# Spreading the rows of C over the partitions: DMA broadcasts from DRAM in place of PE matmuls and ScalarE copies

## The chip, the cores and the metric

One Trainium2 chip, all 8 cores. Core c works on batch c // 4 and owns one block of 128 of its 512 tokens; the first two stages (mixer and cross-attention) are computed whole on each core of a batch, the last stage (attention with experts) for its own block. There is no exchange between cores. The metric is the device time of the slowest core, in microseconds (us), as the median of the runs.

## The reference, cut to what matters

A decoder layer: x is [2, 512, 128], and three sublayers follow each other, each with a residual and a LayerNorm: a state-space mixer, cross-attention with 16 heads over 77 context tokens, and attention with experts. The change lies in the mixer:

```
dbc = u @ W_x                                    # u: 256 channels, dbc: 64 + 16 + 16 columns
dt_raw, Bm, Cm = dbc[:64], dbc[64:80], dbc[80:96]
delta = clip(softplus(dt_raw @ W_dt + b_dt), 0.001, 0.1)
h = exp(delta * A) * h + delta * u * Bm          # 16 states n for each channel, step by step in time
y = sum over n of h[n] * Cm[n]  +  u * D
out = y * silu(res) @ W_out
```

Cm has one row of 512 numbers for each of the 16 states, and every channel is multiplied by the same row.

## The kernel before, in words

Channels lie on the partitions (256 channels are two groups h of 128), time along the free axis. Time is cut into two halves of 256 steps, the 16 states into 8 pairs; one pair in one half is a unit, and 16 units u = 0 to 15 run one after another, first all of half 0, then of half 1. One tile of a unit holds 2 states x 2 channel groups x 256 steps, 1024 columns (1028 with a column in front of each segment, which carries the state over).

What one unit does, by engine, with the lines of the kernel:
- PE, `spread_b` (L488): a matmul with a selecting matrix copies the two rows of B to all 128 partitions in PSUM; `spread_c` (L502) does the same with the two rows of C. Both read `bc_parts`, in which each float32 row stands as three bfloat16 parts that add up to it.
- ScalarE, `decays` (L1285): four exponentials. `c_take` (L1297): copies C's spread rows from PSUM to `c_rep` in SBUF, three buffers in turn (the third is the tile `xT`). `carry` (L1290): takes a unit's last states to the second half.
- VectorE, `scan_input` (L924): delta * u times B out of PSUM. `scan` (L945): the recurrence along time.
- GpSimd, `products` (L1458): the states times `c_rep`.
- PE, `add_states` (L514): adds the products up in PSUM.

Each engine works off its own instructions in the order written, and semaphores join them. `spread_b` is issued three units ahead and `spread_c` two; VectorE issues the input of unit u ahead of the scan of unit u - 1. Product u waits for scan u, for `c_rep` u, and for the sum of unit u - 2; scan u waits for product u - 2, whose states it overwrites. Between units VectorE does other work of the second half: `cap(1)` (L864, L867), `take_bc(1)` (L855 to L858) at u = 3, `step_sizes(1)` (L883, L885) at u = 6. `take_bc` makes `bc_parts` out of PSUM in four operations, each of which waits for the one before.

SyncE issues the DMAs on one queue in the order written: all inputs and weights first (L346 to L364), then three small broadcasts of the attention mask from SBUF to SBUF (L370), then nothing until the result is stored (L375).

After the scans VectorE goes on with cross-attention (L1050 onward), whose scores PE computes from L603.

Of the kernel before, what the change touches and what calls it, by code (L numbers as in the profile page):

```python
# [44 lines left out]
E = 8  # L45
NEG = 1.0e9
LN_EPS = 1e-5
DT_MIN, DT_MAX = 0.001, 0.1
# [55 lines left out]
def decoder_layer(nc, a, out):  # L104
    with ExitStack() as ctx:
# [62 lines left out]
        dt_raw = sb("dt_raw", [DTR, HALVES, TH])  # L168
        bc_rest = sb("bc_rest", [64, TH])
        bc_parts = sb("bc_parts", [96, HALVES, TH], BF16)  # L170
# [125 lines left out]

        def c_bank(u):
            return 2 if u % 2 == 0 else 4

        def out_bank(hf):  # L300
# [8 lines left out]
        def spread_bank(g):  # L309
# [12 lines left out]
            "dtraw_ready", "bc_ready", "wdt_psum", "e_ready", "ecap_ready", "w_ready", "back_ready", "logsum_ready", "log_ready",  # L322
            "delta_ready", "fills_ready", "warm_ready", "sel_ready", "diag_ready", "nega_ready", "third_ready", "b_psum", "c_psum",
            "dbu_done", "decay_ready", "scan_done", "carry_done", "crep_ready", "prod_done", "sum_done", "g_ready",
            "wout_psum", "dve_chain", "var_ready", "rstd_ready", "resid_ready", "x1_ready", "x1T_psum", "x1T_ready", "q_psum", "qT_ready",
# [8 lines left out]
            "n2_ready", "n2T_psum", "n2T_ready", "n2sq_ready", "hx_ready", "h_psum", "inter_ready", "down_psum",  # L334
            "x3_ready", "stored", "expa_ready")}

        block = ctx.enter_context(nc.Block())

        @block.sync
        def _(sp):  # L340
# [38 lines left out]
        def _(pe):  # L379
# [111 lines left out]

            def spread_c(u):

                hf, m = divmod(u, PAIRS)
                if u >= 2:

                    pe.wait_ge(s["crep_ready"], u - 1)
                elif u == 1:

                    pe.wait_ge(s["kv_ready"], 2)  # L500
                for i in range(2):
                    mm = pe.matmul(ps[:, c_bank(u), TH * i:TH * (i + 1)], sel32[:, NS + 2 * m + i, :], bc_parts[:, hf, :],  # L502
                                   start=True, stop=True)
                mm.then_inc(s["c_psum"], 1)

            def add_states(u):
# [54 lines left out]

            pe.wait_ge(s["e_ready"], HV)
            spread_c(0)
            spread_b(1)
            spread_c(1)
            warm_up(60, SPARE)
            spread_b(2)
            for u in range(UNITS):
                if u == PAIRS + 5:
                    x1_transposes(0)  # L570
                if u + 3 < UNITS:
                    spread_b(u + 3)
# [12 lines left out]
                if u < UNITS - 3:  # L585
                    add_states(u)


            def x_scores(i):
                hf, k = divmod(i, KH)  # L590
                if i >= 2:

                    pe.wait_ge(s["xpT_ready"], i - 1)
                    fill(f"S{i}", x_bank(i))
                else:

                    pe.wait_ge(s["dbu_done"], UNITS)
                    pe.wait_ge(s["crep_ready"], UNITS)
# [229 lines left out]
        def _(dve):  # L828
# [23 lines left out]
            def take_bc(hf):  # L852

                bc = ps[DTR:96, dbc_bank(hf), 0:TH]
                link(dve.tensor_copy(bc_parts[0:32, hf, :], bc))  # L855
                link(dve.tensor_tensor(bc_rest[32:64, :], bc, bc_parts[0:32, hf, :], ALU.subtract))
                link(dve.tensor_copy(bc_parts[32:64, hf, :], bc_rest[32:64, :]))
                dve.tensor_tensor(bc_parts[64:96, hf, :], bc_rest[32:64, :], bc_parts[32:64, hf, :],  # L858
                                  ALU.subtract).then_inc(s["bc_ready"], 1)
# [379 lines left out]
        def _(act):  # L1239
# [51 lines left out]

            def c_take(u):
                act.wait_ge(s["c_psum"], u + 1)
                if u >= 3:

                    act.wait_ge(s["prod_done"], u - 2)
# [12 lines left out]
            for u in range(UNITS):  # L1309
                act.wait_ge(s["delta_ready"], u // PAIRS + 1)  # L1310
                if u >= 3:

                    act.wait_ge(s["scan_done"], u - 2)
                decays(u)
                if u == UNITS - 1:
                    x1T_take(0)
                c_take(u)
                if 0 <= u - 2 < PAIRS:
                    act.wait_ge(s["scan_done"], u - 1)
                    carry(u - 2)  # L1320
                if u == 3:
                    dt_log(1)
# [91 lines left out]
        def _(pool):  # L1414
# [36 lines left out]
            def products(u):  # L1451

                pool.wait_ge(s["scan_done"], u + 1)
                pool.wait_ge(s["crep_ready"], u + 1)
                if 2 <= u < UNITS - 1:

                    pool.wait_ge(s["sum_done"], u - 1)
                pool.tensor_tensor(products_of[u].rearrange("p (n h) t -> p n h t", n=2),  # L1458
                                   states[:, u % 2, :, 1:].rearrange("p (n h) t -> p n h t", n=2),
                                   c_rep[u % 3].unsqueeze(2).to_broadcast([P, 2, HV, TH]),  # L1460
                                   ALU.mult).then_inc(s["prod_done"], 1)
# [116 lines left out]
```

## Time and profile before

| | |
|---|---|
| Runs, median | 204.21 us (203.39, 204.21, 205.73) |
| Profiled execution: span of the slowest core (core 6) | 201.4 us |
| Spans of the other cores | 196.6 to 200.2 us |
| PE, PEld busy | 158.3, 102.2 us |
| VectorE, ScalarE, GpSimd busy | 141.0, 67.1, 75.0 us |
| DMA queue: packets, MB | 9506, 5.68 |
| The 16 scans, first start to last end | 29.4 to 105.4 us |

PE is the array's matmuls, PEld its weight loads, DVE is VectorE, ACT ScalarE, POOL GpSimd, SPq the queue on which SyncE issues DMAs. Busy time is counted over the whole span, from an instruction's start to its end. The profiled execution's time is known by its span alone; the runs' median lies 2.8 us above it, their lowest 2.0 us.

### The profile page before, as it was taken

To read this page: it belongs to the slowest core of one execution; us is meant where nothing else is said; L and a number is where in the kernel's file an instruction comes from. 1 tells how busy PE (TensorE), PEld (TensorE's weight loads), DVE (VectorE), ACT (ScalarE), POOL (GpSimd) and SP (SyncE) were. 2 spreads that over 40 slices of the span, in tenths; PEclk is the share of its full clock that TensorE was granted. 3 is DMA by queue.
4 is the path that set the end of the run, shared out by engine and by line. 5 is a ranking of instruction groups with operands and counts; after the bars stand their busy time and mean duration, and the time that the engine had idled before them with its cause. 6 is when DMAs were issued, how large, how long until landed. Compare 5 with 4: busy or idle time off the path is not lost.

```text
span 201.4 us, 2254 instructions; the slowest of 8 cores (196.6 to 201.4 us)
## 1 busy us (share of the span) xinstructions
PE 158.3 (79%) x788; PEld 102.2 (51%) x788; DVE 141.0 (70%) x221; ACT 67.1 (33%) x147; POOL 75.0 (37%) x63
## 2 busy tenths in 40 slices
PE   7897864654739744995789787999889999998970
PEld 6686652222314222572235374658646787956560
DVE  0336899999999999999999962274662725412364
ACT  2122758562143655364010262026201013033120
POOL 3029734492992555554447010014124800000131
PEclk9999995799675999699669997599965599999996
DMA  2998920000000000000000000000000000000000
GB/s 89 257 233 214 265 59 0 0 3 0 0 3 0 0 0 0 0 0 0 2 3 0 0 0 0 0 0 3 0 2 0 0 3 0 0 3 0 0 0 13
DMA packets 9516, 5.81 MB, mean 29 GB/s; under 512 B 840, under 2 KB 9173, under 8 KB 9506
## 3 DMA queue, kind: packets, MB, share of 16 engines
q1 hardware_dynamic: 9506, 5.68, 10.6%
q8 instruction: 6, 0.10, 0.2%
q14 instruction: 4, 0.03, 0.0%
HBM read 5.60 MB, written 0.07 MB: 28 GB/s over the span
## 4 chain that ended last, share of the span: by engine, by line
PE 37%; DVE 22%; issue 17%; POOL 8%; ACT 6%; DMA 4%; SPq 3%; POOLq 0%; DVEq 0%; ACTq 0%
DVE states L945 6%; POOL prod L1458 5%; PE ps L630 5%; PE ps L711 5%; PE ps L514 4%; DMA x_wv<-in_L_xattn_Wv 4%; PE ps L718 4%; DVE d_bu L924 2%; PE ps L390 2%; PE ps L603 2%; ACT decay L1285 2%; PE ps L614 2%; POOL soft L1513 2%; PE ps L702 2%; DVE xp L1058 1%
## 5 line engine op out<-in xcount | busy, mean ns | idle before, releaser
L514 PE MATMUL ps<-prod,const 128*128 128x512 f32 x60 | 37.0, 752 | 20.3 <-POOL prod L1458 20.3
L1458 POOL TENSOR_TENSOR prod<-states,c_rep 128x1024 f32<-128x1024 f32 x10 | 23.8, 2383 | 28.3 <-DVE states L945 23.6
L945 DVE TENSOR_TENSOR_SCAN states<-decay,d_bu 128x1028 f32<-128x1028 f32 x11 | 30.0, 2727 | 0.0
L514 PEld LDWEIGHTS ps<-prod,const 128*128 128x128 f32 x60 | 12.5, 228 | 34.0 <-POOL prod L1458 21.3
L1469 POOL TENSOR_TENSOR rstd<-var_eps,minus_half 128x2 f32<-128x2 f32 (+1 forms) x6 | 3.9, 654 | 63.5 <-DVE var_eps L977 63.4
L1285 ACT ACTIVATE decay<-delta,neg_a 128x256 f32<-128x256 f32 x44 | 18.6, 497 | 3.0 <-DVE delta L883 3.0
L924 DVE TENSOR_TENSOR d_bu<-du,ps 128x1024 f32<-128x1024 f32 x16 | 19.2, 1201 | 0.1
L1458 POOL TENSOR_TENSOR prod<-states,xT 128x1024 f32<-128x1024 f32 x5 | 13.0, 2598 | 8.0 <-DVE states L945 8.0
L390 PE MATMUL ps<-pick_bf,ident_bf 128*128 128x512 bf16 x51 | 15.2, 418 | 0.0
L603 PE MATMUL ps<-k_diag,qT 128*128 128x512 f32 (+1 forms) x24 | 14.0, 675 | 1.1 <-ACT qT L1305 1.1
L945 DVE TENSOR_TENSOR_SCAN states<-early,d_bu 128x1028 f32<-128x1028 f32 x5 | 14.7, 2941 | 0.0
L1297 ACT ACTIVATE c_rep<-ps 128x512 f32<-128x512 f32 x11 | 6.5, 593 | 22.0 <-PE ps L502 22.0
L1328 ACT ACTIVATE xp<-xp 128x1232 f32<-128x1232 f32 x4 | 4.9, 1230 | 24.4 <-DVE xp L1058 24.4
L630 PEld LDWEIGHTS ps<-v_diag,soft 128*128 128x128 f32 (+1 forms) x80 | 9.9, 202 | 1.8 <-ACT soft L1341 1.6
L488 PEld LDWEIGHTS ps<-bc_parts,sel 96*128 96x128 bf16 x32 | 3.3, 110 | 14.5 <-issue 14.3
L488 PE MATMUL ps<-bc_parts,sel 96*128 96x256 bf16 x32 | 7.0, 303 | 4.6 <-DVE d_bu L924 4.6
L630 PE MATMUL ps<-v_diag,soft 128*128 128x27 f32 (+1 forms) x80 | 10.1, 279 | 0.6 <-ACT soft L1341 0.5
L711 PE MATMUL ps<-prod,w_k 128*128 128x256 f32 x32 | 10.3, 452 | 0.0
L718 PEld LDWEIGHTS ps<-w_v,prod 128*128 128x128 f32 x64 | 9.3, 209 | 0.5
L718 PE MATMUL ps<-w_v,prod 128*128 128x128 f32 x64 | 9.3, 293 | 0.0
L1165 DVE TENSOR_TENSOR prod<-nT,ps 128x512 f32<-128x512 f32 x8 | 5.4, 683 | 5.1 <-PE ps L702 5.1
L1051 DVE TENSOR_REDUCE xs_max<-ps 128x16 f32<-128x1232 f32 x3 | 4.3, 1437 | 6.7 <-PE ps L604 6.7
(223 smaller groups left out, 296.7 us busy)
## 6 DMA issues: line engine op xcount, KB each, us to landing
w<-in_L_ffn_w SPq DMA_DIRECT2D x2, 512.0 KB, 7.5
early<-in_L_attn_conv_k SPq DMA_DIRECT2D x1, 512.0 KB, 5.2
w_k<-in_L_ffn_k_proj SPq DMA_DIRECT2D x1, 512.0 KB, 7.7
w_v<-in_L_ffn_v_proj SPq DMA_DIRECT2D x1, 512.0 KB, 9.9
w_q<-in_L_ffn_q_proj SPq DMA_DIRECT2D x1, 512.0 KB, 8.5
w_o<-in_L_ffn_o_proj SPq DMA_DIRECT2D x1, 512.0 KB, 7.4
xp<-in_consts SPq DMA_DIRECT2D x1, 385.0 KB
const<-in_consts SPq DMA_DIRECT2D x1, 258.0 KB, 8.1
```

The costliest lines, as they stand in the source:

```text
L390: pe.matmul(bank(at), ident_bf[:], pick_bf[:].rearrange("p k t -> p (k t)"), start=True, stop=True)
L488: mm = pe.matmul(ps[:, u % 2, TH * i:TH * (i + 1)], sel32[:, 2 * m + i, :], bc_parts[:, hf, :], start=True, stop=True)
L514: mm = pe.matmul(bank(y_bank(hf)), ident, products_of[u][:, HV * i:HV * (i + 1), :], start=(m == 0 and i == 0), stop=(m == PAIRS - 1 and i ...
L603: pe.matmul(ps[:, at, 0:w], qT[:, hf, P * k:P * k + P], k_diag[:, c:c + w], start=True, stop=False)
L630: mm = pe.matmul(ps[:, XAV, HD1 * h0:HD1 * (h0 + HC)], xpT[i % 2][0:rows, j, :], v_diag[0:rows, j, :], start=(j == 0), stop=True, skip_gro ...
L711: mk = pe.matmul(ps[:, K_BANKS[hf], 0:TH], w_k[:, e, :], xe[:, g % 4, i, :], start=(e == 0), stop=(e == E - 1), skip_group_check=True)
L718: mv_ = pe.matmul(ps[:, V_BANKS[hf], P * k:P * (k + 1)], xe[:, g % 4, i, P * k:P * k + P], w_v[:, e, :], start=(e == 0 and k == 0), stop=( ...
L924: dve.tensor_tensor(d_bu[:, m, :, 1:].rearrange("p (n h) t -> p n h t", n=2), du[:, hf].unsqueeze(1).to_broadcast([P, 2, HV, TH]), halves_ ...
L945: dve.tensor_tensor_scan(states[:, u % 2].rearrange("p q t -> p (q t)"), decay[u % 3].rearrange("p q t -> p (q t)"), d_bu[:, m].rearrange( ...
L1285: act.activation(decay[u % 3][:, q, 1:], delta[:, hf, h, :], ACT.Exp, scale=neg_a[:, h, n:n + 1]).then_inc(s["decay_ready"], 1)
L1297: act.activation(c_rep[u % 3].rearrange("p n t -> p (n t)"), bank(c_bank(u)), ACT.Copy).then_inc(s["crep_ready"], 1)
L1458: pool.tensor_tensor(products_of[u].rearrange("p (n h) t -> p n h t", n=2), states[:, u % 2, :, 1:].rearrange("p (n h) t -> p n h t", n=2) ...
```

## The change

A tensor `c_rows` in DRAM is added. `take_bc` first copies all 32 rows of B and C from PSUM to a new SBUF tile `bc_rows`, and makes `bc_parts` from that tile. SyncE stores the 16 rows of C of one half to `c_rows`, waits for the store, and then issues one transfer per unit that reads that unit's two rows (2 KB) and writes them to all 128 partitions of `c_rep` (256 KB). From unit 3 on a transfer waits for the product that used its buffer last. The products wait for the transfer. `spread_c` and `c_take` are gone, and so are the waits on them.

```diff
+            def spread_c(u):
+                hf, m = divmod(u, PAIRS)
+                if u >= C_BUFS:
+                    sp.wait_ge(s["prod_done"], u - C_BUFS + 1)
+                sp.dma_start(c_rep[u % C_BUFS], a["c_rows"][hf:hf + 1, 2 * m:2 * m + 2, :].to_broadcast([P, 2, TH])
+                             ).then_inc(c_landed[u % C_BUFS], 16)
+            def store_c(hf):
+                sp.wait_ge(s["bcrows_ready"], hf + 1)
+                sp.dma_start(a["c_rows"][hf], bc_rows[DTR + NS:96, hf, :]).then_inc(s[f"c_stored{hf}"], 16)
+            store_c(0)
+            sp.wait_ge(s["c_stored0"], 16)
+            for u in range(C_BUFS):
+                spread_c(u)
             sp.wait_ge(s["masksmall_ready"], 1)
...
+            for u in range(C_BUFS, HALVES * PAIRS):
+                if u == PAIRS:
+                    store_c(1)
+                    sp.wait_ge(s["c_stored1"], 16)
+                spread_c(u)
...
-            spread_c(0)
             spread_b(1)
-            spread_c(1)
...
-                if u + 2 < UNITS:
-                    spread_c(u + 2)
...
-                bc = ps[DTR:96, dbc_bank(hf), 0:TH]
+                bc = bc_rows[DTR:96, hf, :]
+                ins = dve.tensor_copy(bc, ps[DTR:96, dbc_bank(hf), 0:TH])
+                ins.then_inc(s["bcrows_ready"], 1)
+                dve.wait_ge(s["bcrows_ready"], hf + 1)
                 link(dve.tensor_copy(bc_parts[0:32, hf, :], bc))
-                link(dve.tensor_tensor(bc_rest[32:64, :], bc, bc_parts[0:32, hf, :], ALU.subtract))
+                link(dve.tensor_tensor(bc_rest[64:96, :], bc, bc_parts[0:32, hf, :], ALU.subtract))
...
-                act.activation(c_rep[u % 3].rearrange("p n t -> p (n t)"), bank(c_bank(u)), ACT.Copy).then_inc(s["crep_ready"], 1)
...
-                c_take(u)
...
-                pool.wait_ge(s["crep_ready"], u + 1)
+                pool.wait_ge(c_landed[u % C_BUFS], 16 * (u // C_BUFS + 1))
```

## Rows read from the trace of the kernel before

**Rows 1.** The page's part 1: engine, busy us (share of the span), instructions.
```profile
PE 158.3 (79%) x788; PEld 102.2 (51%) x788; DVE 141.0 (70%) x221; ACT 67.1 (33%) x147; POOL 75.0 (37%) x63
```

**Rows 2.** Groups by line, VectorE, 28 to 110 us: busy, mean ns | idle before.
```profile
L945 DVE TENSOR_TENSOR_SCAN states<-decay,d_bu 128x1028 f32<-128x1028 f32 x11 | 30.0, 2727 | 0.0
L924 DVE TENSOR_TENSOR d_bu<-du,ps 128x1024 f32<-128x1024 f32 x16 | 19.2, 1201 | 0.1
```

**Rows 3.** Timeline, VectorE and GpSimd: start, duration us, instruction, idle before.
```profile
35.78 2.29 DVE L945 TENSOR_TENSOR_SCAN states<-decay,d_bu 128x1028 f32<-128x1028 f32 x1
...
65.56 2.18 POOL L1458 TENSOR_TENSOR prod<-states,c_rep 128x1024 f32<-128x1024 f32 x1 [4.09 <-DVE states L945]
66.51 3.38 DVE L945 TENSOR_TENSOR_SCAN states<-decay,d_bu 128x1028 f32<-128x1028 f32 x1
69.98 2.17 POOL L1458 TENSOR_TENSOR prod<-states,c_rep 128x1024 f32<-128x1024 f32 x1 [2.24 <-DVE states L945]
```

**Rows 4.** Instructions of lines 502 and 1297: ns min/median/max, first and last start.
```profile
L502 PE MATMUL ps<-bc_parts,sel x32: 270/272/421, 23.8 to 100.3; 96*128 96x256 bf16 x32
L1297 ACT ACTIVATE c_rep<-ps x11: 575/597/597, 29.1 to 100.7; 128x512 f32<-128x512 f32 x11
```

**Rows 5.** Waits, whole span: who waited for whom, us, times, longest.
```profile
POOL prod L1458 <- DVE states L945: 31.6, 11, 4.2
```

**Rows 6.** Timeline: the first scan and the first two products.
```profile
29.44 2.30 DVE L945 TENSOR_TENSOR_SCAN states<-decay,d_bu 128x1028 f32<-128x1028 f32 x1
31.82 2.17 POOL L1458 TENSOR_TENSOR prod<-states,c_rep 128x1024 f32<-128x1024 f32 x1 [4.67 <-ACT c_rep L1297]
38.15 2.18 POOL L1458 TENSOR_TENSOR prod<-states,c_rep 128x1024 f32<-128x1024 f32 x1 [4.16 <-DVE states L945]
```

**Rows 7.** Chain of waits: first and last of its pieces on C's path.
```profile
29.23 0.48 ACT c_rep L1297
...
66.50 0.23 PE ps L502 x2
```

**Rows 8.** Timeline around the first take_bc.
```profile
18.05 0.42 DVE L855 CAST bc_parts<-ps 32x256 bf16<-32x256 f32 x1
19.27 0.47 DVE L858 TENSOR_TENSOR bc_parts<-bc_rest,bc_parts 32x256 bf16<-32x256 f32 x1
19.86 0.73 PEld L431 LDWEIGHTS ps<-dt_raw,w_dt 64*128 64x128 f32 x4 [0.18 <-issue]
22.07 0.42 DVE L850 COPY dt_raw<-ps 64x256 f32<-64x256 f32 x1 [0.49 <-PE ps L418]
```

**Rows 9.** Timeline around the second take_bc.
```profile
40.29 3.26 POOL L1509 TENSOR_TENSOR soft<-soft 128x512 f32<-128x512 f32 x1
42.97 0.42 DVE L856 TENSOR_TENSOR bc_rest<-ps,bc_parts 32x256 f32<-32x256 f32 x1
43.42 0.28 DVE L857 CAST bc_parts<-bc_rest 32x256 bf16<-32x256 f32 x1
43.51 2.23 POOL L1458 TENSOR_TENSOR prod<-states,xT 128x1024 f32<-128x1024 f32 x1
43.74 2.27 DVE L858 TENSOR_TENSOR bc_parts<-bc_rest,bc_parts 32x256 bf16<-32x256 f32 x1
```

**Rows 10.** Timeline of SyncE's queue: issue of the three mask broadcasts.
```profile
21.77 3.90 SPq L370 DMA_DIRECT2D mask_parts<-mask_small  x3
```

**Rows 11.** The tile mask_parts: from a DMA's issue to its landing.
```profile
DMA to landing us min/median/max: 3.2/3.3/5.0
```

**Rows 12.** DMA issues: KB of one, median us from issue to landing.
```profile
w_in<-in_L_attn_W_in SPq DMA_DIRECT2D x1, 256.0 KB, 4.0
```

**Rows 13.** Stretches: busy us PE, PEld, DVE, ACT, POOL; PEclk, DMA share, GB/s.
```profile
25.00:26.00 1.00, 1.00 (x22) 1.00 (x20) 0.97 (x2) 0.00 (x0) 1.00 (x1) 1.00 1.00 278
27.00:28.00 1.00, 1.00 (x18) 0.82 (x15) 0.97 (x2) 0.48 (x2) 0.14 (x1) 1.00 0.00 0
...
60.00:62.00 2.00, 2.00 (x4) 0.73 (x3) 2.00 (x1) 0.00 (x0) 1.47 (x1) 0.50 0.03 8
```

More of the change, by code:

```diff
@@ L46 @@
 NEG = 1.0e9
+C_BUFS = 3
 LN_EPS = 1e-5
@@ L168, in decoder_layer @@
         dt_raw = sb("dt_raw", [DTR, HALVES, TH])
-        bc_rest = sb("bc_rest", [64, TH])
+        bc_rows = sb("bc_rows", [96, HALVES, TH])
+        bc_rest = sb("bc_rest", [96, TH])
         bc_parts = sb("bc_parts", [96, HALVES, TH], BF16)
@@ L295, in decoder_layer @@
         V_REP, SPARE = 6, 5
-        def c_bank(u):
-            return 2 if u % 2 == 0 else 4
         def out_bank(hf):
@@ L322, in decoder_layer @@
             "dtraw_ready", "bc_ready", "wdt_psum", "e_ready", "ecap_ready", "w_ready", "back_ready", "logsum_ready", "log_ready",
-            "delta_ready", "fills_ready", "warm_ready", "sel_ready", "diag_ready", "nega_ready", "third_ready", "b_psum", "c_psum",
-            "dbu_done", "decay_ready", "scan_done", "carry_done", "crep_ready", "prod_done", "sum_done", "g_ready",
+            "delta_ready", "fills_ready", "warm_ready", "sel_ready", "diag_ready", "nega_ready", "third_ready", "b_psum", "bcrows_ready", "c_stored0", "c_stored1",
+            "dbu_done", "decay_ready", "scan_done", "carry_done", "prod_done", "sum_done", "g_ready",
             "wout_psum", "dve_chain", "var_ready", "rstd_ready", "resid_ready", "x1_ready", "x1T_psum", "x1T_ready", "q_psum", "qT_ready",
@@ L335, in decoder_layer @@
             "x3_ready", "stored", "expa_ready")}
+        c_landed = [sem(f"c_landed{i}") for i in range(C_BUFS)]
         block = ctx.enter_context(nc.Block())
@@ L490, in spread_b @@
                 mm.then_inc(s["b_psum"], 1)
[L492 to L504, printed above, removed]
             def add_states(u):
@@ L597, in x_scores @@
                     pe.wait_ge(s["dbu_done"], UNITS)
-                    pe.wait_ge(s["crep_ready"], UNITS)
                 pe.wait_ge(s["qT_ready"], hf + 1)
@@ L852, in take_bc @@
             def take_bc(hf):
-                bc = ps[DTR:96, dbc_bank(hf), 0:TH]
+                bc = bc_rows[DTR:96, hf, :]
+                ins = dve.tensor_copy(bc, ps[DTR:96, dbc_bank(hf), 0:TH])
+                ins.then_inc(s["bcrows_ready"], 1)
+                dve.wait_ge(s["bcrows_ready"], hf + 1)
                 link(dve.tensor_copy(bc_parts[0:32, hf, :], bc))
-                link(dve.tensor_tensor(bc_rest[32:64, :], bc, bc_parts[0:32, hf, :], ALU.subtract))
-                link(dve.tensor_copy(bc_parts[32:64, hf, :], bc_rest[32:64, :]))
-                dve.tensor_tensor(bc_parts[64:96, hf, :], bc_rest[32:64, :], bc_parts[32:64, hf, :],
+                link(dve.tensor_tensor(bc_rest[64:96, :], bc, bc_parts[0:32, hf, :], ALU.subtract))
+                link(dve.tensor_copy(bc_parts[32:64, hf, :], bc_rest[64:96, :]))
+                dve.tensor_tensor(bc_parts[64:96, hf, :], bc_rest[64:96, :], bc_parts[32:64, hf, :],
                                   ALU.subtract).then_inc(s["bc_ready"], 1)
@@ L1290, in carry @@
                 act.activation(d_bu[:, m, :, 0], states[:, m % 2, :, SEG - 1], ACT.Copy).then_inc(s["carry_done"], 1)
[L1292 to L1296, printed above, removed]
-                act.activation(c_rep[u % 3].rearrange("p n t -> p (n t)"), bank(c_bank(u)), ACT.Copy).then_inc(s["crep_ready"], 1)
             def x1T_take(hf):
@@ L1459, in products @@
                                    states[:, u % 2, :, 1:].rearrange("p (n h) t -> p n h t", n=2),
-                                   c_rep[u % 3].unsqueeze(2).to_broadcast([P, 2, HV, TH]),
+                                   c_rep[u % C_BUFS].unsqueeze(2).to_broadcast([P, 2, HV, TH]),
                                    ALU.mult).then_inc(s["prod_done"], 1)
@@ L1565 @@
     aps["small"] = nc.dram_tensor("in_small", [P, SMALL_COLS], F32, kind="ExternalInput").ap()
+    aps["c_rows"] = nc.dram_tensor("c_rows", [HALVES, NS, TH], F32, kind="Internal").ap()
     aps["consts"] = nc.dram_tensor("in_consts", [P, CONST_COLS], F32, kind="ExternalInput").ap()
```

## The prediction

> **What bounds the kernel now.** I read the page's busy shares first, then VectorE's groups by line in the scan stage, then the timeline of that stage, then the waits. PE has the largest share, 79% [rows 1], but a share over the whole span mixes stages; C is spread only between 24 and 101 us [rows 4]. In that stretch VectorE is never idle: its scans had 0.0 us of idle time before them and its 16 scan inputs 0.1 us in all [rows 2]. So nothing that PE, ScalarE or a transfer hands to VectorE arrives late there.
>
> The scans also say why a unit takes the time it does. One that starts while GpSimd is idle takes 2.29 us; one that starts inside a product takes 3.38 us, though it is the same instruction [rows 3]. The second starts at 66.51 inside the product of 65.56 to 67.74, and 3.38 - 2.29 = 1.09 us of it is wait until that product is nearly over. Scan and product run one after the other, and the next product starts when the scan is done: products start 69.98 - 65.56 = 4.42 us apart, which is 2.18 of product plus 2.29 of scan, within 0.05. The scan input (1.20 us) lies beside the product. GpSimd's waits agree: 31.6 us in 11 waits for scans [rows 5]; for `c_rep` it waited once, at 31.82, and that scan had ended at 29.44 + 2.30 = 31.74, so C was 0.1 us late in one unit at most [rows 6]. The scan stage is a chain of VectorE and GpSimd, and C's path is beside it.
>
> **What is removed.** On PE 32 matmuls of 272 ns, 8.7 us; on ScalarE 16 copies of 597 ns (11 into c_rep, 5 of the same shape into xT), 9.6 us [rows 4]. Cover: PE's and ScalarE's successors in this stage are VectorE and GpSimd, which don't wait for them. PE runs two units ahead; even at half clock (60 to 62 us, granted clock 0.50, PE busy 2.00 of 2.00) VectorE stays busy 2.00 of 2.00 [rows 13]. I price the removal at 0. Its bounds: the chain of waits passes through six pieces on C's path, from the first to the last shown, 2.5 us together [rows 7], so a gain of at most 2.5; below, 0, as a removed instruction delays nobody. I take 0, because the idle column ahead of VectorE is nearest to the question.
>
> **What is added on VectorE: the copy and the changed operands of take_bc.** Before, four operations ran from 18.05 to 19.27 + 0.47 = 19.74, 1.69 us [rows 8]. Now: a copy from PSUM (0.42, as the PSUM-reading cast), a cast from SBUF (0.28, as L857 [rows 9]), a subtraction from SBUF (0.47, as L858), the same 0.28 and 0.47, and four gaps of 0.03: 1.92 + 0.12 = 2.04 us, 0.35 more.
> - First half. PE's next matmul loads weights at 19.86, 0.12 us after take_bc ends and after 0.18 of idle time; VectorE then waits 0.49 us for PE at 22.07 [rows 8], so PE's delay is passed on whole and VectorE's own 0.35 is covered. PE was released by take_bc or ended its earlier work within 0.15 of it: +0.2 to +0.35; I take +0.3. SyncE's store waits for the copy, but SyncE is busy with weights until 21.77 [rows 10], later than the copy's end. Upper bound +1.1: the two operations that newly read SBUF alone also wait for GpSimd, each as long as it takes itself, 0.35 + 0.28 + 0.47.
> - Second half. Here VectorE is the path, so everything counts. Before: from 42.51, 0.46 ahead of L856, to 43.74 + 2.27 = 46.01. L856, one operand in PSUM, took its normal 0.42 while GpSimd's L1509 ran; L858, both operands in SBUF, took 2.27 in place of 0.47, ending 0.27 after the product of 43.51 to 45.74 [rows 9]. After: copy to 42.96; the SBUF cast follows when L1509 lets go (by 43.42, when L857 ran), to 43.70; then the product holds the subtraction until 46.01, where L858 ended; then 0.31 and 0.50 more: 46.82. That is **+0.8**. Bounds: if the five run through before the product, VectorE ends at 44.55, the product moves to 44.5 to 46.7 and the next scan to 46.7 from 47.18, -0.5; if the product holds already the cast, +1.3. GpSimd then waits for the next scan in any case, so the shift is carried on.
>
> By the rows alone one could also let the new subtraction behave as L856 did, unhindered by GpSimd; the two halves would then cost 0.35 and 0.45, 0.8 in all. The Trainium skill ("SBUF — State Buffer", section "Who interferes with whom") says that a VectorE instruction with two SBUF inputs contends with a GpSimd instruction that reads SBUF, and whichever issues first makes the other wait. By that rule the subtraction is held; the trace agrees, 2.27 against 0.42 us.
>
> **What is added on SyncE's queue and as transfers.** The first store is issued at about 21.8, where the first mask broadcast stood; that took 5.0 us to land behind the weights [rows 11], so the store lands at about 26.8, when the queue is empty (278 GB/s in 25 to 26, 0 in 27 to 28 [rows 13]). The three spreads follow; 256 KB of w_in took 4.0 us with other inputs ahead of it [rows 12], so C's first tile is there by 30.9. It is wanted at 31.74 + 0.3: hidden with some 1 us to spare, and the second only at 38.15 [rows 6]. The mask broadcasts queue behind the store and the spreads, some 7 us later, landing by 36; PE uses them after 102 us. From unit 3 on, a transfer is issued when product u - 3 ends and wanted two periods and a wait later: 3 x 4.42 - 2.17 = 11.1 us for some 4 us. The second half's store follows product 4 and precedes product 8 by more than three periods. GpSimd's wait for the landing replaces its wait for `c_rep`, one for one. The new traffic, 4 MB over some 75 us, is 56 GB/s. What it costs VectorE or GpSimd I set at 0: L855 took 0.42 us at 18 us with weights streaming, the same 0.42 that L856 took at 43 us without. A gain from it is excluded, as nothing waits for C.
>
> **Sum.** 0 + 0.3 + 0.8 + 0 = +1.1 us. The span of 201.4 becomes 202.5; the median stands 2.8 us above the span, which I leave as it is: 204.21 + 1.1 = **205.3 us**. After the scans, VectorE, then PE set the end with nothing changed, so the shift goes through. About 1% (2.0 us) is what a measurement of this kernel can tell from no change, so this counts as no change.
>
> **Rivals.**
> - *The repeated read is slow, and transfers become the bound* (slower). No transfer of before reads the same 2 KB 128 times. It decides from the point where 256 KB take longer than a unit: 262 KB / 4.42 us = 59 GB/s. At 50 GB/s a tile takes 5.2 us, 16 take 84, the last lands at 27 + 84 + 2 = 113, and product 15, which can follow the last scan's end at 105.4, moves by some 7: 211 us. If the row were served as by one of 16 engines (278 / 16 = 17 GB/s), 15 us a tile, +180 us. For it: nothing like it is in the trace. Against: streams here ran at 278 GB/s, five times the need [rows 13]. In the trace: GpSimd waiting for DMA in each unit. Chance 0.11. The Trainium skill ("DMA: Bandwidth & Descriptors", "Latency and other measured facts") has copies whose rows fall in step in HBM drop to 103 GB/s; an estimate from it is 2.5 us a tile, by which this rival would not decide. No row here shows such a case.
> - *Only the first tiles are late.* Store plus spread need more than 5.3 us after 27. GpSimd then has 4.16 us of idle time to absorb it [rows 6], but scan and product change places once, 1.1 us: 204.21 + 2.2 = 206.4. Chance 0.11.
> - *The chain of waits is right and C's path counts.* -2.5 + 1.1 = -1.4: 202.8 us. For it stand the six pieces; against it the missing idle time on VectorE. Chance 0.06.
> - *The spreads don't use 16 engines*, so the change doesn't do what it says: this ends as the first rival and is in its chance.
>
> **How the numbers follow.** Forecast 0.64; the three rivals 0.28; 0.08 for what I don't see, half on each side. The forecast's own range, from -0.3 to +2.4 by the bounds and some 0.5 of run-to-run spread, is 203.4 to 207.1. With the late tiles and the C path added 0.81 is held: 202.6 to 208.0. Faster by over 1%: 0.06 (a part of the last rival, half of the unseen). Slower by over 1% (206.25): 0.11 + 0.07 of the late tiles + 0.06 of the forecast's upper bounds + 0.03 = 0.27. The same: 0.67.
>
> **What would show it.** Right: no idle time ahead of VectorE's scans and GpSimd's waits still on scans, products 4.4 us apart; the second take_bc some 0.8 us longer with one SBUF operation stretched by a product; c_rep landing 3 to 4 us after issue; the stage after the scans as long as before. Wrong: GpSimd waiting for DMA beyond the first product; products further apart than 4.4; VectorE or GpSimd instructions longer while transfers run; a stage after 110 us whose granted clock differs.

## The result and the profile after

The changed kernel takes 206.23 us (median of 21 runs) against 205.06 us (21 runs) for the kernel before, interleaved on one chip. The ratio is 1.006, 95% interval 1.0031 to 1.0089: slower by 0.6%, about 1.2 us. The forecast of +1.1 us, "the same" within 1%, holds. The forecast time was 205.3 us; 0.85 of the 0.93 us between it and 206.23 is the kernel before, which took 205.06 over these runs and not the 204.21 that the forecast started from. In the experiments below a ratio is to the kernel before, on the same chip in the same sitting; runs in which the cores of one die were slowed down are left out, and where few are left the interval is wide.

The page of the changed kernel, its head, part 1 (as [rows 1]) and two lines of part 6 (DMA issues: KB of one, median us from issue to landing):

```profile
span 202.6 us, 2182 instructions; the slowest of 8 cores (199.3 to 202.6 us)
...
PE 159.3 (79%) x756; PEld 101.4 (50%) x756; DVE 142.7 (70%) x223; ACT 59.2 (29%) x131; POOL 73.0 (36%) x63
...
c_rep<-c_rows SPq DMA_DIRECT2D x11, 256.0 KB, 3.3
xT<-c_rows SPq DMA_DIRECT2D x5, 256.0 KB, 3.2
```

32 matmuls and 16 ScalarE copies are gone, and ScalarE's busy time fell by 7.9 us; the span is 1.2 us longer all the same. VectorE has two instructions and 1.7 us more.

Groups by line, VectorE, 28 to 112 us, answering to [rows 2], and the wait that answers to [rows 5] (us, times, longest):

```profile
L954 DVE TENSOR_TENSOR_SCAN states<-decay,d_bu 128x1028 f32<-128x1028 f32 x11 | 30.0, 2729 | 0.0
L933 DVE TENSOR_TENSOR d_bu<-du,ps 128x1024 f32<-128x1024 f32 x16 | 19.2, 1202 | 0.1
```
```profile
POOL prod L1459 <- DVE states L954: 37.8, 12, 5.4
```

The chain of VectorE and GpSimd is the one of before: scans and scan inputs of the same length within 2 ns, no idle time ahead of them, and products that wait for scans. On this core none waits for a DMA.

Timeline of VectorE and GpSimd: the first take_bc, its successor on dt_raw, the second take_bc and three products of the steady stretch, answering to [rows 8], [rows 9] and [rows 3]:

```profile
19.39 0.42 DVE L861 COPY bc_rows<-ps 32x256 f32<-32x256 f32 x1
20.93 0.42 DVE L867 TENSOR_TENSOR bc_parts<-bc_rest,bc_parts 32x256 bf16<-32x256 f32 x1
24.30 0.42 DVE L856 COPY dt_raw<-ps 64x256 f32<-64x256 f32 x1 [1.31 <-PE ps L443]
...
42.45 3.26 POOL L1510 TENSOR_TENSOR soft<-soft 128x512 f32<-128x512 f32 x1
44.68 0.42 DVE L861 COPY bc_rows<-ps 32x256 f32<-32x256 f32 x1
45.13 0.72 DVE L864 CAST bc_parts<-bc_rows 32x256 bf16<-32x256 f32 x1
45.67 2.22 POOL L1459 TENSOR_TENSOR prod<-states,xT 128x1024 f32<-128x1024 f32 x1
45.89 2.28 DVE L865 TENSOR_TENSOR bc_rest<-bc_rows,bc_parts 32x256 f32<-32x256 f32 x1
48.20 0.28 DVE L866 CAST bc_parts<-bc_rest 32x256 bf16<-32x256 f32 x1
48.52 0.42 DVE L867 TENSOR_TENSOR bc_parts<-bc_rest,bc_parts 32x256 bf16<-32x256 f32 x1
48.97 1.22 DVE L933 TENSOR_TENSOR d_bu<-du,ps 128x1024 f32<-128x1024 f32 x1
...
68.50 2.17 POOL L1459 TENSOR_TENSOR prod<-states,c_rep 128x1024 f32<-128x1024 f32 x1 [4.09 <-DVE states L954]
72.90 2.17 POOL L1459 TENSOR_TENSOR prod<-states,c_rep 128x1024 f32<-128x1024 f32 x1 [2.23 <-DVE states L954]
77.31 2.18 POOL L1459 TENSOR_TENSOR prod<-states,xT 128x1024 f32<-128x1024 f32 x1 [2.23 <-DVE states L954]
```

Read the second take_bc from the top. The copy reads PSUM and takes 0.42 us while L1510 runs on GpSimd. The cast reads SBUF alone: it is let go 0.14 us after L1510 ends at 45.71. By then the product has started, and the subtraction, both operands in SBUF, lasts 2.28 in place of 0.42, until the product is over. The last two run free. From 44.68 to 48.94 that is 4.26 us; the same stretch of the kernel before is 3.50 on every core. Products are 4.40 us apart afterwards, as before.

To see where the time went I cut each core's timeline at the same instructions and take the median of the cores: (a) the first dt_raw copy to the first scan input, (b) scan input 0 to scan input 4, which holds the second take_bc, (c) scan input 4 to 15, (d) scan input 15 to the last gating product (gT), (e) from there to the end of VectorE's last instruction (the store of the result, some 2 us, comes after it).

| us | a | b | c | d | e, by core |
|---|---|---|---|---|---|
| before | 10.56 | 17.86 | 53.78 | 17.03 | 78.9 to 82.6 |
| after | 11.39 | 18.62 | 53.78 | 17.03 | 78.9 to 82.6 |

The scans (c) and the stretch behind them (d) are untouched, and e covers the same range; b has +0.76. The +0.83 in a is more than the forecast's 0.3. Two stretches show why this one execution can't settle it (us from the start; busy us of PE, PEld, DVE, ACT, POOL; granted TensorE clock, DMA share, GB/s). The third line is the kernel before, on the same core of its own execution:

```profile
12.00:16.00 4.00, 4.00 (x20) 3.52 (x19) 3.72 (x5) 1.28 (x3) 1.61 (x3) 1.00 1.12 260
16.00:23.00 7.00, 7.00 (x31) 5.41 (x30) 3.64 (x13) 2.79 (x7) 2.80 (x6) 0.81 1.01 258
...
16.00:23.00 7.00, 6.49 (x33) 4.83 (x32) 3.83 (x14) 3.70 (x10) 4.20 (x7) 1.00 0.92 241
```

PE is busy all the time, at a granted clock of 1.00 (2.4 GHz) until 16 us, and then at 0.81, between its two levels of 1.2 and 2.4 GHz (0.81 also in the single microseconds from 18 and from 20 us). In the execution of the kernel before this stretch ran at 1.00 on all eight cores, as the one at 25 us does [rows 13]. The second dt_raw copy then waits 1.31 us for PE, against 0.49 in [rows 8] (up to 0.72 on the other cores).

One step went less well than forecast, the first transfers. SyncE's queue (issue, us), and product 0 on another core, core 4:

```profile
20.65 2.24 SPq L380 DMA_DIRECT2D c_rows<-bc_rows  x1
27.20 0.81 SPq L374 DMA_DIRECT2D c_rep<-c_rows  x2
28.05 0.43 SPq L374 DMA_DIRECT2D xT<-c_rows  x1
28.60 1.80 SPq L389 DMA_DIRECT2D mask_parts<-mask_small  x3
```
```profile
32.61 2.17 POOL L1459 TENSOR_TENSOR prod<-states,c_rep 128x1024 f32<-128x1024 f32 x1 [5.96 <-DMA c_rep<-c_rows]
```

The store is issued at 20.65 and the spreads, which wait for it, at 27.20: 6.5 us where the forecast took 5.0 (5.3 to 6.9 on the eight cores). On core 4 the product then waited for the transfer, 0.55 us longer than the other seven cores' products waited for their scan, and scan input 4 came 0.55 later there.

### The profile page after: what moved, and what is told of

The parts are those of the page before. It is cut to its first block, busy times and chain, and to the rows that moved or that the text cites. A ratio compares the mean times of both kernels' runs of the same rounds, so it can differ in the third digit from the quotient of the medians.

```text
span 202.6 us, 2182 instructions; the slowest of 8 cores (199.3 to 202.6 us)
## 1 busy us (share of the span) xinstructions
PE 159.3 (79%) x756; PEld 101.4 (50%) x756; DVE 142.7 (70%) x223; ACT 59.2 (29%) x131; POOL 73.0 (36%) x63
## 4 chain that ended last, share of the span: by engine, by line
DVE 38%; PE 37%; issue 14%; ACT 3%; POOL 2%; DMA 2%; DVEq 0%; SPq 0%; POOLq 0%
DVE states L954 14%; DVE d_bu L933 6%; PE ps L636 5%; PE ps L717 4%; PE ps L724 4%; PE ps L434 4%; PE ps L427 3%; PE ps L415 2%; DMA w_in<-in_L_attn_W_in 2%; PE ps L620 2%; PE ps L609 2%; DVE du L894 2%; PE ps L708 1%; DVE xp L1067 1%; DVE xs_max L1060 1%
## 5 line engine op out<-in xcount | busy, mean ns | idle before, releaser
L525 PE MATMUL ps<-prod,const 128*128 128x512 f32 x60 | 39.3, 792 | 22.0 <-POOL prod L1459 22.0
L609 PE MATMUL ps<-k_diag,qT 128*128 128x512 f32 (+1 forms) x24 | 13.4, 647 | 1.1 <-ACT qT L1307 1.1
L1294 ACT ACTIVATE early<-delta,neg_a 128x256 f32<-128x256 f32 x20 | 8.5, 496 | 7.4 <-DVE states L954 5.4
L636 PEld LDWEIGHTS ps<-v_diag,soft 128*128 128x128 f32 (+1 forms) x80 | 9.2, 192 | 1.3 <-ACT soft L1342 1.2
L717 PE MATMUL ps<-prod,w_k 128*128 128x256 f32 x32 | 9.8, 432 | 0.0
L636 PE MATMUL ps<-v_diag,soft 128*128 128x27 f32 (+1 forms) x80 | 9.5, 271 | 0.3 <-ACT soft L1342 0.2
L1299 ACT ACTIVATE d_bu<-states 128x4 f32<-128x4 f32 x8 | 1.7, 208 | 23.1 <-DVE states L954 23.1
L409 PE MATMUL ps<-ones_bf 128*128 128x128 bf16 x94 | 7.6, 256 | 1.0 <-POOL ones_bf L1416 1.0
```

The costliest lines, as they stand in the source:

```text
L525: mm = pe.matmul(bank(y_bank(hf)), ident, products_of[u][:, HV * i:HV * (i + 1), :], start=(m == 0 and i == 0), stop=(m == PAIRS - 1 and i ...
L636: mm = pe.matmul(ps[:, XAV, HD1 * h0:HD1 * (h0 + HC)], xpT[i % 2][0:rows, j, :], v_diag[0:rows, j, :], start=(j == 0), stop=True, skip_gro ...
L717: mk = pe.matmul(ps[:, K_BANKS[hf], 0:TH], w_k[:, e, :], xe[:, g % 4, i, :], start=(e == 0), stop=(e == E - 1), skip_group_check=True)
L1294: act.activation(decay[u % 3][:, q, 1:], delta[:, hf, h, :], ACT.Exp, scale=neg_a[:, h, n:n + 1]).then_inc(s["decay_ready"], 1)
```

## The experiments

Theory, from the prediction: the loss is take_bc's longer way over VectorE, at both halves; taking C off PE and ScalarE is worth nothing, and the transfers cost nothing. Rivals: the transfers cost the chain something, or the slower opening (a) is the change's own doing.

**The two kernels once more**, unchanged, on another chip.

> The changed kernel once more, for a second profile. Theory (VectorE's longer take_bc sets the loss): the second take_bc takes 4.25 us again against 3.50 before, and from its end to the last scan input 53.8 us as before; +1.0 to +1.3 us in time, ratio 1.005 to 1.006. Open is the opening stage: from the first dt_raw copy to the first scan input it took 11.37 us against 10.57, of which 0.31 is take_bc and 0.5 fell together with a granted clock of 0.81 on PE between 16 and 28 us, where the kernel before had 1.00. If that clock belongs to the change, the 0.81 and the 11.37 come back; if it belonged to that one execution, the clock is 1.00 here and the stretch takes 10.8 to 10.9.

> The kernel before once more, for a second profile of it. If the granted clock of 0.81 in the opening stage comes and goes with executions of either kernel, it may show here, and then the stretch from the first dt_raw copy to the first scan input takes some 11.0 us; with the clock at 1.00 it takes 10.57 again. Second take_bc 3.50 us and 53.8 us from its end to the last scan input in either case.

Measured: after 205.05 us against 203.03 (ratio 1.0076, 1.0043 to 1.0109); before, once more, a = 10.56, b = 17.85. The first take_bc of the changed kernel in this execution (core 3), the dt_raw copy behind it, and the granted clock:

```profile
18.65 0.42 DVE L861 COPY bc_rows<-ps 32x256 f32<-32x256 f32 x1
20.19 0.42 DVE L867 TENSOR_TENSOR bc_parts<-bc_rest,bc_parts 32x256 bf16<-32x256 f32 x1
22.93 0.41 DVE L856 COPY dt_raw<-ps 64x256 f32<-64x256 f32 x1 [0.68 <-PE ps L443]
```
```profile
16.00:23.00 7.00, 6.65 (x33) 4.95 (x31) 3.71 (x14) 3.64 (x11) 3.21 (x6) 1.00 0.93 240
```

With the clock at 1.00 the changed kernel's opening is a = 10.84 or 10.85 on seven cores and 10.87 on the eighth: **+0.28**, where the forecast had +0.3. b is 18.62, +0.76. So the 0.81 belonged to the execution and not to the change; why one execution has it and another not, no run shows. On a third chip it shows again, with transfers and without (the doubled transfers and the kernel without C, below), and there a is 11.59 with take_bc as before (and C's work left out), 11.39 with the longer one: at that clock the 0.28 doesn't show. The ratio, 1.0076, is above the 1.005 to 1.006 expected; its interval reaches them.

**The longer take_bc alone.** The kernel before, C still spread by matmuls and copies, with only this:

```diff
-                bc = ps[DTR:96, dbc_bank(hf), 0:TH]
+                bc = bc_rows[DTR:96, hf, :]
+                ins = dve.tensor_copy(bc, ps[DTR:96, dbc_bank(hf), 0:TH])
...
-                link(dve.tensor_tensor(bc_rest[32:64, :], bc, bc_parts[0:32, hf, :], ALU.subtract))
+                link(dve.tensor_tensor(bc_rest[64:96, :], bc, bc_parts[0:32, hf, :], ALU.subtract))
```

> One part of the change alone: the kernel before, with only its take_bc replaced by the changed one (copy to bc_rows first, parts made from SBUF). C still goes by PE and ScalarE; no store, no transfers. Theory: the whole loss is here: second take_bc 4.25 us, first 1.96, time +1.05 to +1.5 us over the kernel before, ratio 1.005 to 1.007, equal to the changed kernel within 0.3 us. Rival (the transfers cost, take_bc is hidden): ratio 1.000 within 0.002.

Measured: ratio 1.0086 (1.0049 to 1.0123), above the 1.005 to 1.007 expected, with an interval that covers them; b = 18.61. a is 10.84 on four cores, the changed kernel's, and 10.97 to 11.03 on the other four, where the first take_bc took 2.09 to 2.15 us in place of 1.96: on core 1 its subtraction took 0.47 and its second cast 0.41, in place of 0.42 and 0.28, with GpSimd's L1434 beside them. Its second take_bc, on the timeline:

```profile
42.92 0.71 DVE L859 CAST bc_parts<-bc_rows 32x256 bf16<-32x256 f32 x1
43.67 2.28 DVE L860 TENSOR_TENSOR bc_rest<-bc_rows,bc_parts 32x256 f32<-32x256 f32 x1
```

The same two stretched instructions and the loss of the changed kernel, within 0.3 us, without a transfer in the kernel.

**The transfers alone.** The changed kernel with take_bc reading PSUM as before, and the copy for the store in a place of its own: behind the first take_bc, and for the second half between the log sum and the first clamp of delta, which waits for GpSimd anyway (with it, in the first half, PE's second matmul on dt_raw waits for the copy).

```diff
+            def take_rows(hf):
+                dve.tensor_copy(bc_rows[DTR:96, hf, :], ps[DTR:96, dbc_bank(hf), 0:TH]).then_inc(s["bcrows_ready"], 1)
...
             take_bc(0)
+            take_rows(0)
```

> The other part alone: C goes by store and transfers as in the change, PE's and ScalarE's C work is gone, but take_bc makes its parts out of PSUM as before, and the copy to bc_rows stands where VectorE waits anyway: in the first half behind the parts (PE's second dt matmul waits for it), in the second half between the log sum and the clamp of delta, where VectorE waits 2 us for GpSimd. Theory: second take_bc back to 3.50 us, first scan input at most 0.2 later than before; time equal to the kernel before within 0.4 us, ratio 0.998 to 1.002, some 1.1 us below the changed kernel. Rival (the transfers cost): it stays at the changed kernel's 1.006. Rival (C's PE and ScalarE work had been on the path): below the kernel before by up to 2.5 us, ratio 0.988.

Measured: 203.16 us, ratio 0.9993 (0.9952 to 1.0035). The loss is gone with the longer take_bc. But product 0 was late on seven of eight cores in the profiled execution (206.08 us, 2.9 above the median, so one of the worse), by 0.2 to 2.6 us, because the first store landed late and the spreads wait for it. Core 3, SyncE's queue and product 0, which its scan (29.68 to 31.98) had released long before:

```profile
20.93 2.96 SPq L380 DMA_DIRECT2D c_rows<-bc_rows  x1
29.09 0.81 SPq L374 DMA_DIRECT2D c_rep<-c_rows  x2
```
```profile
33.79 2.17 POOL L1464 TENSOR_TENSOR prod<-states,c_rep 128x1024 f32<-128x1024 f32 x1 [6.42 <-DMA c_rep<-c_rows]
```

What that costs depends on what changes places with the product: b was 17.68 on this core and 17.9 to 18.8 on the others (18.7 to 18.8 on four of them), against 17.86.

**The transfers alone, with an early store.** As the last, and SyncE issues w_o, w_1 and w_2 behind the first three spreads instead of ahead of the store:

```diff
+            experts((w_k, "k_proj", "qkv"), (w_v, "v_proj", "qkv"), (w_q, "q_proj", "qkv"))
...
             for u in range(C_BUFS):
                 spread_c(u)
+            experts((w_o, "o_proj", "o"), (w_1, "w1", "moe"), (w_2, "w2", "moe"))
```

> The change's transfers with take_bc as it was before, the copy for the store behind the first take_bc and ahead of the second delta clamp, and the issues of w_o, w_1 and w_2 moved behind the first three spreads in SyncE's queue. Theory: the transfers cost the chain nothing once the first tile lands early: product 0 starts 0.08 us after scan 0 ends on all eight cores, scan inputs 0 to 15 as in the kernel before, ratio 0.996 to 1.002. Rival 1: the added traffic lowers the clock that TensorE is granted later on, with no instruction of the scan stage longer: mean clock 0.01 below the kernel before's, time from the last gate to the end 0.5 to 1 us longer, ratio 1.003 to 1.008. Rival 2: the later weights now arrive too late for attention: an idle time with a weight tile's DMA as its releaser.

Measured: 202.03 us against 202.70, ratio 0.9977 (0.995 to 1.0004). SyncE's queue and product 0 (scan 0: 28.33 to 30.63):

```profile
19.01 0.33 SPq L381 DMA_DIRECT2D c_rows<-bc_rows  x1
20.63 0.82 SPq L375 DMA_DIRECT2D c_rep<-c_rows  x2
```
```profile
30.70 2.17 POOL L1466 TENSOR_TENSOR prod<-states,c_rep 128x1024 f32<-128x1024 f32 x1 [4.68 <-DVE states L961]
```

The store now lands in 1.6 us on this core, in 1.4 to 3.3 on the eight, and product 0 starts 0.08 us after its scan on all eight cores. a, b, c, d are 10.57, 17.87, 53.77, 17.03: the kernel before's to 0.01 us. Of the first rival only the clock shows: its mean over the runs is 0.876 against 0.883 of the kernel before, near the 0.01 that the rival named, but the time is not longer, and e is 78.4 to 82.6, as in the second execution of the kernel before. That mean includes the scan stage, where VectorE has no idle time for PE to cause. Of the second rival nothing shows: no wait for a weight of the experts appeared.

**The transfers doubled**, twice: first in the changed kernel, then, as the first left too few runs to judge by, in the kernel with the early store. Each of the thirteen later spreads is sent a second time, into a tile that is free until the second norm:

```diff
+                if u >= C_BUFS:
+                    if u > C_BUFS:
+                        sp.wait_ge(dup_landed, 16 * (u - C_BUFS))
+                    sp.dma_start(nrm[:].rearrange("p h k c -> p h (k c)"),
+                                 a["c_rows"][hf:hf + 1, 2 * m:2 * m + 2, :].to_broadcast([P, 2, TH])).then_inc(dup_landed, 16)
```

> The changed kernel with each spread from unit 3 on issued twice, the second time into a tile that nobody reads at that time: 29 transfers of 256 KB in place of 16. Theory (transfers are hidden and disturb nobody): equal to the changed kernel, ratio to the kernel before 1.004 to 1.010; products, scans and scan inputs keep their lengths of 2.17, 2.29 and 3.38, and 1.20 us. Rival (the traffic costs VectorE or GpSimd time, so that part of the 1.2 us is its): another 0.5 us or more, ratio above 1.010, and longer instructions.

Measured: ratio 1.0144 (1.0072 to 1.0217) from two runs. That is above what the theory allowed and in the range of the rival (above 1.010), but without the longer instructions that the rival asked for: a to d were the changed kernel's to 0.01 us in the median, and e, where nothing is transferred, was 80.7 to 82.6, inside the range seen elsewhere.

> The kernel with take_bc as before, the moved copies and the early store (0.9977 of the kernel before), with each of the thirteen later spreads sent twice, the second time into a tile that is free until the second norm: 29 transfers of 256 KB in place of 16. It settles what doubling left open in the changed kernel (1.0144 there, with two undisturbed runs only). Theory: traffic costs the chain nothing, also when doubled: scan inputs 0 to 15 within 0.2 us of the 71.6 us of the single form, from the last gate to the end as there (some 80 us, by core 78.4 to 82.6), ratio 0.995 to 1.003. Rival: the traffic lowers the clock that TensorE is granted later, or comes in the way of the weights: mean clock 0.01 to 0.02 below the single form's 0.876, time from the last gate to the end longer by 1 us or more, ratio 1.004 to 1.012.

Measured: 0.9989 (0.9956 to 1.0022). The stretch from 50 to 100 us in the single form and in this one (columns as above), the scans' group, and the tile c_rep:

```profile
50.00:100.00 50.00, 33.21 (x93) 15.68 (x94) 49.83 (x32) 16.46 (x42) 28.47 (x13) 0.83 0.16 53
...
50.00:100.00 50.00, 32.12 (x90) 14.61 (x90) 49.83 (x32) 17.68 (x45) 29.57 (x13) 0.80 0.52 107
```
```profile
L967 DVE TENSOR_TENSOR_SCAN states<-decay,d_bu 128x1028 f32<-128x1028 f32 x11 | 30.0, 2726 | 0.0
```
```profile
DMA to landing us min/median/max: 4.7/5.8/6.7
```

At 107 GB/s, twice the single form's 53, a scan takes the same 2.73 us and a, b, c, d are 10.56, 17.87, 53.77, 17.03; the mean granted clock is the single form's 0.876. A transfer now lands in 4.5 to 5.8 us (median by core), and on five cores one or two products were let go by a landing and not by their scan, without a cost in any stretch. So the 1.0144 was not the traffic's price; what it was, two runs can't tell.

**C's work taken away, nothing in its place.** The products use a constant tile (in the third buffer the tile xT as it stands) in place of the spread rows, so the rows of C are not in the output.

```diff
-            spread_c(0)
-            spread_c(1)
...
-                c_take(u)
...
-                pool.wait_ge(s["crep_ready"], u + 1)
```

> The kernel before with C's spreading taken out and nothing in its place: no spread_c, no c_take, no store, no transfer; take_bc as before. The products multiply by a tile filled once with ones (and by xT in the third buffer), so the numbers are not C's. It prices the removal alone. Theory (VectorE and GpSimd set the scan stage): 0 +- 0.4 us, ratio 0.998 to 1.002, first dt_raw copy to last gate 99.2 us as before. Rival (the pieces of C's path in the chain of waits are real): up to 2.5 us faster, ratio 0.988.

Measured: ratio 0.9966 (0.9938 to 0.9995), faster by 0.1 to 1.3 us and outside the 0.998 to 1.002 expected; b, c, d are 17.86, 53.77, 17.03, those of the kernel before. Its scans and scan inputs:

```profile
L926 DVE TENSOR_TENSOR_SCAN states<-decay,d_bu 128x1028 f32<-128x1028 f32 x11 | 30.0, 2727 | 0.0
L905 DVE TENSOR_TENSOR d_bu<-du,ps 128x1024 f32<-128x1024 f32 x16 | 19.2, 1202 | 0.1
```

The scan stage gains nothing at all from C's matmuls and copies going. Where the 0.7 us come from isn't in these stretches: a, 11.59 at the lower clock, has no counterpart of the kernel before at that clock, and e, 78.5 to 82.6, varies by more.

**take_bc out of the chain.** Four runs tried to win by it: the remainder of the subtraction stays in PSUM (`rest = ps[DTR:96, dbc_bank(hf), TH:2 * TH]`), so that no instruction of take_bc has two SBUF operands, and the second take_bc moves from unit 3 to the opening, beside GpSimd's k_diag (a product of kT with a constant, 2.3 to 2.8 us). First behind the log sum (the addition `log_dt + r_dt`, ahead of the first clamp of delta), in the changed kernel with the early store, where the copy for the store takes its place at unit 3, and in the kernel before:

```diff
                     link(dve.tensor_tensor(log_dt[:, 0], log_dt[:, 0], r_dt[:, 0], ALU.add))
+                    take_bc(1)
...
-                if u == 3:
-                    take_bc(1)
```

> C by transfers, with the two weak places mended. take_bc keeps its remainder in PSUM (columns 256 to 511 of the same bank), so that no operation has two operands in SBUF or copies from SBUF; the second half's take_bc stands between the log sum and the clamp of delta, where VectorE waits 2 us for GpSimd; the copies to bc_rows stand behind the first take_bc and in its old place at u = 3. SyncE issues the first store and the first three spreads ahead of the last three weights. Theory: the second take_bc (3.5 us) leaves the chain, but the product of 2.2 us that it waited for is still there, so the chain gains some 1.4 us against the kernel before: ratio 0.991 to 0.995, first dt_raw copy to last gate 97.8 us against 99.24. Rival (VectorE's time at u = 3 is not on the path): 0.998 to 1.002.

> The same take_bc, in PSUM and early, in the kernel before, with C by PE and ScalarE as it was. Theory (it makes no difference by which way C is spread as long as nothing is added to VectorE): equal to e7_bc_early within 0.4 us, ratio 0.991 to 0.995 to the kernel before. Rival (the transfers relieve PE and ScalarE to some use): e7_bc_early is faster than this one by 0.5 us or more.

Measured: with transfers 1.0011 (0.9975 to 1.0048), a miss; the kernel before so changed 0.9933 (0.9888 to 0.9978). The second lies in its expected range, but not by the expected mechanism: the two were to be equal within 0.4 us and lie 1.6 apart, while their a to d take 100.25 and 100.07 us, hardly less than the 100.25 in the same sitting with take_bc at unit 3 (the kernel without C). Where the rest of its gain comes from is open. The opening of the first, its log sum and what follows:

```profile
25.82 2.56 DVE L896 TENSOR_TENSOR soft<-soft 128x512 f32<-128x512 f32 x1
28.42 0.42 DVE L865 CAST bc_parts<-ps 32x256 bf16<-32x256 f32 x1
```

In this execution (granted clock 0.81 from 16 to 23 us) k_diag started ahead of the log sum and held it; take_bc behind it was then free to run but fully exposed. No run shows this order at 1.00. a was 13.22, against 11.59 in the same sitting with take_bc at unit 3, and b 14.78 in place of 17.86; c gave back 1.4 (1.8 without transfers), with scans and products meeting in another order. Then ahead of the log sum:

```diff
+                    take_bc(1)
                     dve.wait_ge(s["log_ready"], 1)
```

> The kernel before (C still spread by matmuls and ScalarE copies), with the second take_bc taken out of the scan stage: its remainder stays in PSUM, and it stands ahead of the log sum of the first half. Theory: with an operand in PSUM none of its four instructions is held by GpSimd, so its 1.8 us lie in the time in which k_diag holds VectorE anyway, whichever instruction k_diag meets; the run of the same four behind the log sum lost 1.9 us of its gain because k_diag had held the log sum ahead of them. Expected: 1.8 us from the last r_dt subtraction to the log sum's start, dt_raw to the first scan input at most 11.4 us (13.2 in that run), scan inputs 0 to 4 some 14.2 us as there, ratio 0.984 to 0.992. Rival: the gain at unit 3 is given back by the changed order of scans and products (the 1.4 us seen between scan inputs 4 and 15 grows to 3): ratio 0.997 to 1.003.

> The transfers of the change, with the second take_bc in PSUM and ahead of the log sum, the copies for the store outside the first half's chain, and the store and first spreads ahead of the last three weights: the best form of the change that the runs so far point to. Theory: the same as its counterpart in which C is spread by matmuls, but for the two copies of 0.42 us on VectorE: 0.2 to 0.9 us behind it, ratio 0.987 to 0.996. Rival: without the matmuls and copies of C the stage of the scans gains once take_bc no longer stands in its way: ahead of its counterpart by over 0.5 us, ratio below 0.985.

Measured: 1.0019 (0.9992 to 1.0045) and 1.0019 (0.9989 to 1.0049), both misses in time. k_diag, the second take_bc and the log sum, in the kernel before so changed; and the stretch from 110 to 190 us on its cores 0 and 1:

```profile
24.04 0.42 DVE L855 CAST bc_parts<-ps 32x256 bf16<-32x256 f32 x1
24.18 2.27 POOL L1440 TENSOR_TENSOR k_diag<-kT,const 128x1232 f32<-128x1232 f32 x1
24.49 0.44 DVE L856 TENSOR_TENSOR ps<-ps,bc_parts 32x256 f32<-32x256 f32 x1
24.96 0.42 DVE L857 CAST bc_parts<-ps 32x256 bf16<-32x256 f32 x1
25.42 0.42 DVE L858 TENSOR_TENSOR bc_parts<-ps,bc_parts 32x256 bf16<-32x256 f32 x1
25.87 1.12 DVE L883 TENSOR_TENSOR soft<-soft 128x512 f32<-128x512 f32 x1
```
```profile
110.00:190.00 80.00, 74.80 (x409) 52.06 (x407) 39.25 (x111) 20.25 (x36) 12.51 (x19) 0.87 0.00 1
...
110.00:190.00 80.00, 71.90 (x440) 52.82 (x439) 41.07 (x131) 21.44 (x38) 14.66 (x21) 0.96 0.00 1
```

The mechanism did what was expected in the kernel before so changed: a = 10.91, b = 14.22, and a to d together 97.86 us against 99.24, 1.4 less on each of the eight cores, though c gave back 1.9 (55.69); with transfers a to d is 98.28, 1.0 less and 0.4 behind, as expected. The time doesn't show it. The first of the two lies in the range of its rival, 0.997 to 1.003, but that rival had c give back 3 us. What the time is made of besides is e, and e goes with the clock: 82.6 us on core 0 (granted 0.87), 78.4 on core 1 (0.96 in this stretch), with the same program. The slowest of eight cores sets the result, but that is not all: averaged over the eight cores and the runs compared, the span fell by 0.4 us only, from 198.5 to 198.1. So most of a gain of 1.4 us in a to d was lost outside them. Whether it moves the moment at which the clock falls is open; no run separates that.

## Why the prediction was right, and what was off

The time and the terms of the sum came out as forecast. One term beside the sum, the spare time of the first tile, was mis-sized, and one premise, that a shift ahead of e goes through to the time, is not shown.

- *Removal at 0.* Shown for the scan stage: with C's work gone and nothing in its place it kept its length to 0.01 us. The pieces of C's path in the chain of waits [rows 7] were no price there. The time fell by 0.1 to 1.3 us, outside these stretches and unexplained; the bound of 2.5 us was not reached. VectorE's missing idle time [rows 2] was the right row to go by.
- *First take_bc, +0.3.* +0.28 at the clock of the kernel before's profile. The instructions that read SBUF took 0.42 where the forecast put 0.47; in that execution nothing on GpSimd held them. In the run with the longer take_bc alone four cores lost 0.13 to 0.19 more there, a small part of the forecast's upper bound. At the lower clock the term isn't seen. There k_diag starts ahead of the log sum and holds VectorE until it is over (log sum 2.56 us in the changed kernel; in the kernel without C the subtraction ahead of it, 2.76), which would cover it; no run separates that.
- *Second take_bc, +0.8.* +0.76, in the order forecast: copy free, cast let go with L1510, subtraction held until the product is over. By the Trainium skill's rule ("SBUF — State Buffer", section "Who interferes with whom") a VectorE instruction with two SBUF inputs and a GpSimd instruction that reads SBUF exclude each other, and the one that issues first makes the other wait. The trace agrees on both sides: 2.28 us for the subtraction with SBUF operands behind the product; 0.42 to 0.44 for all four instructions with an operand in PSUM, three of them started while k_diag ran.
- *Transfers at 0.* Right on the chain: 256 KB in 3.2 to 3.3 us (medians of the slowest core; 3.1 to 4.7 on the eight), in 5.8 when doubled, and no scan or product longer either way. The rival of a slow repeated read is ruled out: it needed less than 59 GB/s, and 107 GB/s were moved.
- *"Some 1 us to spare" for the first tile.* This term was mis-sized. The store took 6.5 us to land (5.3 to 6.9 by core) where 5.0 were taken from the mask broadcasts [rows 11]; it was issued 1.1 us earlier than the forecast had it, which by luck made up for most of that. It stood right behind three 512 KB weights; with those behind it, it landed in 1.4 to 3.3. In the first profiled execution one core of eight was late by 0.55 us, in the second none by more than 0.02; with take_bc as before, where the first scan ends 0.3 to 0.8 us earlier and the spreads were issued at 27.6 to 29.1, seven of eight were late. That is the rival "only the first tiles are late", at work on single cores in the changed kernel; its 1.1 us as a price was too simple, as b moved by -0.2 to +0.9.
- *Sum.* +1.1 forecast; a to d are 1.03 us longer in the execution at the same clock (0.28 + 0.76, less rounding), and the ratio gives 1.2 us (0.6 to 1.8). Once more, and with the longer take_bc alone, the ratios gave 1.5 and 1.8 us, 0.5 to 0.7 over what a to d show there; the intervals, from 0.9 and 1.0 up, cover the difference.
- *"The shift goes through."* Not shown in general. The loss of 1.0 us in a to d came with a longer time in three measurements; the gain of 1.4 us with take_bc ahead of the log sum did not come with a shorter one. That the sum meets the time so closely owes something to luck.

## What to carry to other kernels

Moving work off an engine that nobody waits for can be worth next to nothing, while what the move adds on the engine that sets the pace is paid: here one more copy, and two operands that changed from PSUM to SBUF, cost more than 18 us of removed PE and ScalarE work [rows 4] gave. Before an operand moves to SBUF, look at what GpSimd runs beside that instruction; a copy that only a store needs can stand where VectorE waits anyway. A small store that transfers wait for belongs ahead of the large weights in its queue, not behind them.

## What the runs showed of the hardware

- A transfer that reads the same 2 KB of DRAM into all 128 partitions lands 256 KB in 3.1 to 4.7 us (median by core; 3.2 to 3.3 on the slowest), near the 4.0 us of an ordinary 256 KB in the opening, with other inputs ahead of it [rows 12]; two such streams moved 107 GB/s at a DMA share of 0.52, at 4.5 to 5.8 us a transfer.
- The granted clock from 16 to 23 us, with the same program, was 1.00 in one execution of the changed kernel and 0.81 to 0.84 by core in another, and the lower one came with and without transfers alike; the opening was longer by 0.55 us (changed kernel, 11.39 against 10.84) to 1.03 (take_bc as before and C's work left out, 11.59 against 10.56).
- The stage after the scans took 78.4 to 82.6 us on cores that ran the same instructions (83.9 on one core of one run), in step with a granted clock of 0.96 to 0.87: in every profiled execution a core at 78.4 had 0.94 or 0.96 over that stage, and one at 82.6 had 0.87. That is more than the change is worth.
